# The k/q image projected behind the tail values, five more tail taps on GpSimd, q and k taps accumulated in PSUM

### What does this kernel compute?

```python
x = x + swin_block(_gn(x))            # layer 0: window attention and MLP
x = x + channel_attention(_gn(x))     # layer 1

def channel_attention(x):             # the reference's _L1_conv_ref, cut
    xn = (x - mu) / jnp.sqrt(var + 1e-05) * ln_w + ln_b          # over the channels
    qkv = dwconv(jnp.einsum('bchw,oc->bohw', xn, w_qkv), w_dw)   # 3x3, per channel
    q, k, v = split in 3, 8 heads of 24 channels
    qn, kn = q / norm(q), k / norm(k)                            # over the pixels
    attn = relu(einsum('bhcn,bhdn->bhcd', qn, kn) * temperature)
    LP = relu(v pooled to 1, 3, 5, 7 squared (48 channels each) and resized linearly)
    HP = concat(dwconv3(v[:72]), dwconv5(v[72:144]), dwconv7(v[144:192]))
    out = Ch ** -0.5 * (attn @ v) + qn * HP + LP
    return einsum('bchw,oc->bohw', out, w_proj)
```

### What does the change do?

The projections' order becomes VT, KQ, VT, KQ, Q0, K0, V0, V0, and ScalarE makes KQ products from then on. Banks for the projection stage rotate over six of the eight PSUM banks; the other two hold the running sums of the q and k taps for both halves of the image (before, the first half accumulated in the image in SBUF). VectorE's tail taps go from 25 to 22, those of ScalarE and GpSimd from 13 to 18, so that TensorE keeps 9. The first GpSimd tap is written straight into the accumulator, and TensorE's tail sums are added to it from a buffer of their own after the sixth addition. The lower parts of the second half are made one pair of taps earlier (LOWER_AT), the squares are taken up after 18 tail taps instead of 16, and the idle matmuls ahead of some steps (KEEP_CLOCK) change: the key `("bkl", 0, 0)` matched no step before, `("bkl", 0, 0, 0)` does.

```diff
--- before.py
+++ after.py
@@ -43,7 +43,7 @@
 QR, TC = HR // 2, W + 2
 SR, SC = HR + 6, W + 6
 
-V_TAPS, N_G = 25, 13
+V_TAPS, N_G = 22, 18
 NV_INNER = 4
 V_LAST1 = (V_TAPS - 2) // 2 * 2 + 1
 G_TAPS = list(range(V_TAPS, V_TAPS + N_G))
@@ -78,12 +78,12 @@
 Q0, K0, V0, VT, KQ = range(5)
 PROJ = (Q0, K0, VT, V0, KQ)
 PROJ_EARLY = [(Q0, 0), (K0, 0)]
-PROJ_LATE = [(VT, 0), (VT, 1), (Q0, 1), (K0, 1)] + [(t, hf) for t in PROJ[3:] for hf in range(2)]
-
-LOWER_AT = 2
+PROJ_LATE = [(VT, 0), (KQ, 0), (VT, 1), (KQ, 1), (Q0, 1), (K0, 1), (V0, 0), (V0, 1)]
+
+LOWER_AT = 1
 
 KEEP_CLOCK = {("gn", 0): 2, ("in", 0, 0): 4, ("bk", 0, 0): 1, ("bk", 1, 0): 5, ("gn", 1): 9, ("in2", 0, 0): 7,
-              ("bkl", 0, 0): 5, ("proj", Q0, 0): 6, ("proj", VT, 0): 8}
+              ("bkl", 0, 0, 0): 6, ("proj", Q0, 0): 6, ("proj", VT, 0): 2}
 KEEP_BEHIND_SUMS = 5
 INNER_FIRST = 2
 GRAM_INNER = (0, 1, 2)
@@ -317,7 +317,7 @@
         tail_w = sb("tail_weights", [128, 2, C], F32, l1s)
 
         edge = sb("v_edges", [128, EDGE_A + EDGE_B], F32, l1s)
-        hpt = [sb(f"hp_tail{i}", [128, HR, W], F32, l1s) for i in range(3)]
+        hpt = [sb(f"hp_tail{i}", [128, HR, W], F32, l1s) for i in range(4)]
         hp0 = sb("hp0", [128, H, W], F32, l1s)
         hpd = sb("hp0_vector", [128, H, W], F32, l1s)
 
@@ -343,7 +343,7 @@
         banks = [ctx.enter_context(nc.psum_tensor(f"bank{i}", [128, 512], F32)) for i in range(8)]
         ps = Banks(banks, [sem(f"bank{i}_full") for i in range(8)], [sem(f"bank{i}_free") for i in range(8)])
         ps.add(range(8), [("gn", 0)] + [use for step in PE_STEPS for use in step_uses(step)] + [("gn", 1)])
-        ps.add(range(8), [("in2", hf, j) for hf in range(2) for j in range(2)] + [("bkl", 0, j, kt) for j in range(2) for kt in range(2)]
+        ps.add((3, 4, 1, 7, 5, 6), [("in2", hf, j) for hf in range(2) for j in range(2)] + [("bkl", 0, j, kt) for j in range(2) for kt in range(2)]
                + [("proj", *p) for p in PROJ_EARLY] + [("bkl", 1, j, kt) for j in range(2) for kt in range(2)] + [("proj", *p) for p in PROJ_LATE])
         ps.add((3, 4, 5), [("cv", V0, 0), ("cv", V0, 1), ("cv", VT, 0)])
         ps.add((6,), [("cv", VT, 1)])
@@ -393,6 +393,7 @@
         vv_ready = sem("v_padded_ready")
         vtp_ready = sem("v_tail_ready")
         taps_q, taps_k, taps_kq = sem("q_taps"), sem("k_taps"), sem("kq_taps")
+        sums_added = sem("tail_sums_added")
         kq_started, kq_products = sem("kq_first_products"), sem("kq_products")
         products_ready, products_added = sem("tail_products"), sem("tail_products_added")
         taps_i = sem("hp_taps")
@@ -447,7 +448,7 @@
                    "wl": (c_wl, wls, wl_in[:, :, :], vec[:, V_GL:V_GL + 2])}
         HALVES = range(2)
         QT = HT // 2
-        SQUARES_AT, POOL_AT = 16, 13
+        SQUARES_AT, POOL_AT = 18, 13
         KQ_BEFORE_TAIL, KQ_BEFORE_VALUES = 7, 11
         QUARTERS_AFTER, SPLIT_IMAGE_AFTER = 5, (7, 8)
 
@@ -493,7 +494,7 @@
             sy.wait_ge(y_stored, 16 * n)
 
         N_LATE = 5
-        INV_AFTER = 4
+        INV_AFTER, SUMS_AFTER = 10, 6
 
         @block.gpsimd
         def _(gp):
@@ -577,14 +578,18 @@
                 gp.tensor_tensor(dst, dst, image(products[n % RING]), ALU.add).then_inc(taps_kq, 1)
 
             acc = hpt[2][:, :, :].rearrange("p row col -> p (row col)")
-            for n in range(len(G_TAPS)):
+            for n in range(1, len(G_TAPS)):
                 gp.wait_ge(products_ready, n + 1)
-                if n == 0:
+                if n > 1:
+                    gp.wait_ge(products_added, n - 1)
+                if n == SUMS_AFTER + 1:
+                    gp.wait_ge(sums_added, 1)
+                gp.tensor_tensor(acc, acc, products[n % RING], ALU.add).then_inc(products_added, 1)
+                if n == SUMS_AFTER:
+                    gp.wait_ge(products_added, n)
                     for i in range(2):
                         ps.wait_taken(gp, ("tt", i))
-                else:
-                    gp.wait_ge(products_added, n)
-                gp.tensor_tensor(acc, acc, products[n % RING], ALU.add).then_inc(products_added, 1)
+                    gp.tensor_tensor(acc, acc, hpt[3][:, :, :].rearrange("p row col -> p (row col)"), ALU.add).then_inc(sums_added, 1)
                 if n == INV_AFTER:
 
                     gp.wait_ge(var_ready, 15)
@@ -1163,16 +1168,6 @@
                     pix = slice(HT * hf + QT * j, HT * hf + QT * j + QT)
                     for kt, dst in enumerate((nch[:, pix], ncb[0:C1, pix])):
                         copy(dst, ps.wait_full(act, ("bkl", hf, j, kt))[0:(C0, C1)[kt], 0:QT]).then_inc(nc_ready, 1)
-            project_out(VT)
-            for t in (Q0, K0):
-                project_half(t, 1)
-            for t in PROJ[3:]:
-                project_out(t)
-
-            act.wait_ge(c_late, 16 * N_LATE)
-            copy(tail_w[C1:C0, 0, :], wps[C1:C0, 1, :]).then_inc(s_tailw, 1)
-            copy(tail_w[0:C1, 1, :], wps[0:C1, 1, :]).then_inc(s_tailw, 1)
-
             kq_made = [-2]
 
             def kq_to(count):
@@ -1189,9 +1184,19 @@
                         act.activation(image(products[n % RING]), src, ACT.Copy, scale=w).then_inc(kq_products, 1)
                     kq_made[0] += 1
 
+            project_half(KQ, 0)
+            project_out(VT)
+            project_half(KQ, 1)
             for hf in HALVES:
                 ps.wait_taken(act, ("proj", KQ, hf))
-            kq_to(6)
+            kq_to(1)
+            for n, (t, hf) in enumerate(((Q0, 1), (K0, 1), (V0, 0), (V0, 1))):
+                project_half(t, hf)
+                kq_to(2 + n)
+            act.wait_ge(c_late, 16 * N_LATE)
+            copy(tail_w[C1:C0, 0, :], wps[C1:C0, 1, :]).then_inc(s_tailw, 1)
+            copy(tail_w[0:C1, 1, :], wps[0:C1, 1, :]).then_inc(s_tailw, 1)
+            kq_to(9)
             act.wait_ge(s_zero1, ZEROED["vtp"])
             inner = slice(3, 3 + HR), slice(3, 3 + W)
             for i in range(2):
@@ -1201,24 +1206,24 @@
                     copy(vtp[0:64, 3 + HR:SR, 3:3 + W], image(bank[64:128, 0:3 * W])).then_inc(ps.freed(("cv", VT, i)), 1)
                 else:
                     copy(vtp[64:128, 0:3, 3:3 + W], image(bank[0:64, (QR - 3) * W:QR * W])).then_inc(ps.freed(("cv", VT, i)), 1)
-            kq_to(8)
+            kq_to(11)
             act.wait_ge(vtp_ready, 2)
             copy(image(tails[0:64, 0, :]), vtp[0:64, inner[0], inner[1]])
             copy(image(tails[64:128, 1, :]), vtp[64:128, inner[0], inner[1]])
             copy(q2[:, :, :], vtp[:, inner[0], inner[1]]).then_inc(vtp_ready, 1)
-            kq_to(10)
+            kq_to(14)
             def product(n):
 
                 dy, dx = divmod(G_TAPS[n], 7)
                 if n == 0:
                     for quarter in range(2):
                         ps.wait_taken(act, ("cv", VT, quarter))
-                if n < RING:
-                    act.wait_ge(taps_kq, 13 + n)
+                elif n <= RING:
+                    act.wait_ge(taps_kq, 13 + n % RING)
                 else:
-                    act.wait_ge(products_added, n - RING + 1)
+                    act.wait_ge(products_added, n - RING)
                 col = V_HP1 + G_TAPS[n]
-                act.activation(image(products[n % RING]), vtp[:, dy:dy + HR, dx:dx + W], ACT.Copy, scale=vec[:, col:col + 1]).then_inc(products_ready, 1)
+                act.activation(image(products[n % RING]) if n else hpt[2][:, :, :], vtp[:, dy:dy + HR, dx:dx + W], ACT.Copy, scale=vec[:, col:col + 1]).then_inc(products_ready, 1)
 
             made = [0]
 
@@ -1232,31 +1237,32 @@
                 bank = ps.wait_full(act, ("cv", V0, hf))
                 copy(vv[:, 2 + HR * hf:2 + HR * hf + HR, 2:2 + W], image(bank[:, :])).then_inc(vv_ready, 1)
                 copy(hpd[:, HR * hf:HR * hf + HR, :], image(bank[:, :])).then_inc(ps.freed(("cv", V0, hf)), 1)
-                kq_to(11 + hf)
+                kq_to(15 + hf)
+            products_to(2)
             affine(eb[0:C1, :, :], image(X0[0:C1, 0:HT]), 0.0, vec[0:C1, V_HB:V_HB + 1]).then_inc(eb_ready, 1)
             for i in range(2):
                 bank = ps.wait_full(act, ("tt", i))
-                copy(hpt[2][:, QR * i:QR * i + QR, :], image(bank[:, 0:QR * W])).then_inc(ps.freed(("tt", i)), 1)
+                copy(hpt[3][:, QR * i:QR * i + QR, :], image(bank[:, 0:QR * W])).then_inc(ps.freed(("tt", i)), 1)
             for j in range(4):
                 use = ("vt", j)
                 if j >= 2:
                     act.wait_ge(vtok_used, j - 1)
                 copy(vtok[:, j % 2, :], ps.wait_full(act, use)[:, 0:2 * C]).then_inc(ps.freed(use), 1)
-                kq_to(13 + j)
+                products_to(3 + j)
             square(0, Q0, taps_q, 18)
-            products_to(1)
+            products_to(8)
             square(1, K0, taps_k, 18)
-            products_to(2)
+            products_to(9)
             square(2, KQ, taps_kq, 16)
-            products_to(6)
```

(9 more changed lines are left out.)

### What does the profiler show before the change?

How to read it: one execution, slowest core, us unless ns; L and a number is a source line. 1 busy time by engine, 2 the same in 40 slices (tenths; PEclk the granted TensorE clock), 3 DMA queues, 4 the chain that set the end, 5 groups by cost and what they waited for, 6 DMA issues and landing times. The chain is left out here.

```text
span 184.2 us, 3717 instructions; the slowest of 8 cores (182.0 to 184.2 us)
## 1 busy us (share of the span) xinstructions
PE 163.4 (89%) x1384; PEld 119.6 (65%) x1384; DVE 142.8 (77%) x335; ACT 100.9 (55%) x215; POOL 77.9 (42%) x141
## 2 busy tenths in 40 slices
PE   0188989999999899999989599898999999998991
PEld 0174668789789788887779398677456833385330
DVE  0739938399997899798974936999999969999522
ACT  2156365627875869152003455369998994965300
POOL 8111699900801121004402610002999899995000
PEclk9999999999999999999999969999999999999999
DMA  5999200000000000000000000002025900000005
GB/s 165 277 313 300 69 2 4 5 0 4 0 4 4 0 0 4 0 2 0 0 0 4 0 0 0 0 20 52 16 48 133 213 8 0 0 4 0 0 0 171
DMA packets 2627, 8.38 MB, mean 45 GB/s; under 512 B 393, under 2 KB 542, under 8 KB 2610
## 3 DMA queue, kind: packets, MB, share of 16 engines
q1 hardware_dynamic: 2610, 8.15, 16.2%
HBM read 5.17 MB, written 0.79 MB: 32 GB/s over the span
## 5 line engine op out<-in xcount | busy, mean ns | idle before, releaser
L596 PE MATMUL bank<-first_constants 128*128 128x128 f32 x94 | 15.2, 321 | 8.3 <-DMA first_constants<-in_first 8.3
L596 PEld LDWEIGHTS bank<-first_constants 128*128 128x128 f32 x94 | 13.9, 230 | 8.8 <-DMA first_constants<-in_first 8.3
L577 POOL TENSOR_TENSOR image<-image,h 128x512 f32<-128x512 f32 x8 | 10.1, 1300 | 22.0 <-ACT h L1189 22.0
L526 POOL TENSOR_TENSOR rs<-ve,neg_half 128x2 f32<-128x2 f32 x12 | 8.5, 706 | 23.6 <-DVE ve L1318 23.2
L1545 DVE SCALAR_TENSOR_TENSOR bank<-vt_padded,first_constants,bank 128x512 f32<-128x512 f32 x22 | 14.8, 744 | 0.0
L1107 ACT ACTIVATE hid<-bank,bias 128x512 f32<-128x512 f32 x12 | 8.1, 685 | 8.3 <-PE bank L596 8.1
L1523 DVE SCALAR_TENSOR_TENSOR image<-raw,first_constants,image 128x512 f32<-128x512 f32 x16 | 10.9, 746 | 0.1
L577 POOL TENSOR_TENSOR image<-image,hp 128x512 f32<-128x512 f32 x8 | 10.1, 1306 | 0.0
L587 POOL TENSOR_TENSOR hp_tail<-hp_tail,h 128x512 f32<-128x512 f32 x7 | 9.2, 1313 | 0.7
L1027 ACT ACTIVATE h<-X,gnb,grs 128x512 f32<-128x512 f32 x2 | 1.5, 808 | 14.5 <-POOL gnb L519 14.5
L596 PE MATMUL bank<-both,w1s 128*128 128x512 f32 x24 | 9.3, 390 | 0.0
(11 more groups left out here) (277 smaller groups left out, 518.6 us busy)
## 6 DMA issues: line engine op xcount, KB each, us to landing
late_constants<-in_late SPq DMA_DIRECT2D x1, 996.0 KB
w_in<-in_w SPq DMA_DIRECT2D x1, 768.0 KB, 10.3
wqkv_in<-in_wqkv SPq DMA_DIRECT2D x1, 704.0 KB, 8.7
wl_in<-in_wl SPq DMA_DIRECT2D x1, 640.0 KB, 12.5
v_edges<-v_padded SPq DMA_DIRECT2D x2, 315.0 KB, 6.0
v_edges<-v_padded SPq DMA_DIRECT2D x2, 288.0 KB, 3.9
X<-in_x SPq DMA_DIRECT2D x1, 512.0 KB, 3.6
out_y<-X SPq DMA_DIRECT2D x2, 256.0 KB, 2.7
```

The lines of the kernel that those rows point to most:

```text
L526: chain.done(gp.tensor_tensor(rs[:, h, own], ve[:, h, own], neg_half[:, own], ALU.pow))
L577: gp.tensor_tensor(dst, dst, image(products[n % RING]), ALU.add).then_inc(taps_kq, 1)
L596: return pe.matmul(dst, lhsT, rhs, start=start, stop=stop, skip_group_check=True)
```

### How fast was the old version?

| | us |
|---|---|
| time, median of 3 runs | 186.08 (186.07 to 186.15) |
| the profiled execution's own time | 186.02 |
| its span, slowest core | 184.2 (cores 182.0 to 184.2) |
| TensorE (PE) busy | 163.4 (89%) |
| VectorE (DVE) busy | 142.8 (77%) |
| ScalarE (ACT) busy | 100.9 (55%) |
| GpSimd (POOL) busy | 77.9 (42%) |

### Faster or slower?

New time over old: 1.0126, so slower.

The changed kernel is slower: 188.17, 188.36 and 188.95 us, 1.0126 times the kernel before (95% interval 1.0098 to 1.0154), about 2.3 us. A fourth run, disturbed on the chip (203.68 us), is in the median of 188.66 us but not in the ratio.

A forecast was written before the change was run, and what follows sets the result against it. The prediction took VectorE to bound the kernel's second half and counted what leaves its queue: 2.0 + 1.4 + 1.0 - 1.3 = 3.1 us faster, so 183.0 us, between 181.6 and 184.9.

The forecast's parts named there:

- The step that failed: Second half, first q tap to attention weights: VectorE is busy almost without a gap and TensorE's last sums follow its end.
- The term of 1 us for a warm clock: Ahead of the first projection: six fillers in idle time keep the clock up, so the chain starts about 1 us earlier.
- The three taps, 2.0 us: VectorE's tail taps: three leave its queue at 0.67 us each, 2.0 us less.
- The wait ahead of the squares, 1.43 us: VectorE's wait before the squares: goes, with two more taps ahead and GpSimd's k/q image finished earlier; 1.4 us less.
- The charge of 1.3 us for the edge copy: ScalarE's edge-sum copy behind 14 products instead of 6: near 155.5 us, VectorE wanting it at 154; 1.3 us lost.
- 7 us sooner and 8.7 us more work: GpSimd: begins 6 to 8 us sooner, has 8.7 us more additions, ends about where it ended (168.35 us).
- The strongest way to the other side: GpSimd starts only 2 us sooner, products delay token copies, tail image 4 to 6 us late: about 188 us; slower 0.08.

### Why was the prediction wrong?

The prediction was 3.1 us faster (183.0 us); the kernel took 1.26% longer. The main cause is the assignment of PSUM banks, which the prediction gave no price. The change let the projections take turns on six banks instead of eight. So the projection of V0 (the first 128 channels of v) had to wait for a bank that VectorE empties late, and the fillers, idle matmuls that are to keep TensorE's clock up, for one that ScalarE had not yet freed. With banks chosen for each projection, and all else of the change kept, the kernel took 184.28 us, 1.06% faster than before. The banks alone turn a gain of about 2 us into a loss of 2.3.

- **The step that failed: that VectorE bounds this half of the kernel and TensorE only follows when it ends,** so that what leaves VectorE's list could be counted in full. TensorE has a chain of its own, from the projections over the convolutions of v and the edge matmuls to the gram matrix, and it was hardly shorter. In the trace of before:

```profile
125.08 4.12 PE L596 MATMUL bank<-raw_vt_quarters,diag_v 64*64 64x256 f32 x72 [0.89 <-issue]
...
142.90 0.92 PE L596 MATMUL bank<-v_tokens,pool_m 128*84 128x192 f32 x6 [0.33 <-ACT v_tokens L1030]
...
148.79 7.15 PE L596 MATMUL bank<-v_edges,diag_edges 128*64 128x512 f32 x32
...
166.21 0.69 PE L596 MATMUL bank<-qk_tokens 128*128 128x144 f32 x4 [0.22 <-ACT qk_tokens L1030]
...
168.94 1.69 PE L596 MATMUL bank<-late_constants,a 128*128 128x192 f32 x12 [0.28 <-DVE a L1596]
```

  The gram matrix was ready at 166.90 us, and VectorE read it at 167.60: 0.7 us to spare; TensorE waited 0.28 us for the weights. So VectorE could gain only 0.7 us, and beyond that no more than TensorE's chain gained. In the changed kernel that chain came later. With the banks put right, it took 54.8 us from VectorE's first tap to the gram matrix instead of 55.7, and VectorE took 57.0 us from that tap to the weights instead of 57.6, where the prediction's terms for the taps, the squares and the edge copy came to 2.1 us less. Most of that run's gain is the earlier first tap. TensorE kept so little because it now waits 1.06 us for the DMA that makes the swapped copy of V0, projected last, and 1.39 us instead of 0.33 for ScalarE's first token copy of v, with two tail products ahead of it (1.25 us).
- **What made it later.** V0's first half takes over the bank of the first half of VT (the tail channels of v), one rotation of six earlier. VectorE reads VT out of it only after six pairs of q and k taps. TensorE stopped for 2.23 us and then projected V0 mostly at the lower clock (0.63 us a matmul instead of 0.39), so that the convolutions began at 126.36 us instead of 125.08, although the projections ahead of V0 had ended at 120 us. Two tail taps fewer on TensorE gave a part back, and the token copy took it again (1.38 us of waiting instead of 0.33): the edge matmuls ended 1.75 us later (157.69 instead of 155.94). With V0 on banks that ScalarE empties at once, the idle time ahead of V0 is gone, VectorE's waits for the pooled values and ahead of the squares are gone with it, and the kernel took 186.8 us; the waits for the edge copy (1.57 us) and the gram matrix (0.41 us) stayed. The Trainium skill, page "TensorE: Matmul & The Clock Gate", section "What's actually happening", says that a hardware block sets the clock by how busy TensorE has lately been; the trace agrees in part: on five cores, the two slowest among them, the granted clock fell from 1.00 before the idle time to a mean of 0.76 to 0.81 in the stretch that holds it (119 to 126 us), and on the other three, which had lost it earlier, at the fillers, it was 1.00 through the same idle time.
- **The term of 1 us for a warm clock.** The fillers did run faster (1.60 us instead of 2.77 on the slowest core), but the term came out at 0: the first tap began at 111.35 us instead of 111.21. The fillers themselves sat behind a bank that ScalarE frees only with its third token quarter (107.72 us), so they began at 107.77 instead of 106.44. With the banks put right, the first tap came at 109.67, 1.5 us earlier than before.
- **The three taps, 2.0 us.** Right: 0.68 us each in the rows after, as before.
- **The wait ahead of the squares, 1.43 us, which was to go.** It became 0.96, with 1.24 us more ahead of the pooled values: ScalarE had to wait for the late convolutions of v. With V0's banks changed both are gone.
- **The charge of 1.3 us for the edge copy** (ScalarE's copy of the edge matmuls' sums, which VectorE waits for) **behind 14 products.** Right in size, 1.55 us, and that by luck: the prediction had the copy near 155.5 us and VectorE ready for it at 154; the copy began at 158.82 us, with the edge matmuls done at 157.69, and VectorE was ready at 158.05. With the copy moved two products forward, the changed kernel took 187.63 us, about 1.1 us less. In the rows, the tap behind the copy (1.51 us instead of 0.76) and the wait for the gram matrix (1.20 instead of 0.43) took back what the shorter wait for the copy (0.47) gave; what fell was the clamp of the weights, from 1.23 to 0.46 us.
- **GpSimd.** Its start came 7.0 us earlier (forecast 6 to 8). But ScalarE, stopped for V0, left it idle for 1.52 and 0.67 us, and it ended at 170.55 us, not where it had (168.35). The prediction's own terms, 7 us sooner and 8.7 us more work, already give about 170 us. Its last addition then met VectorE's clamp, which took 1.23 us instead of 0.23. With 17 products, and one tail tap more on TensorE, the clamp took 0.23 us again and the time stayed (188.59 us): the gram matrix came later, and TensorE had no idle time left ahead of the weights' product. What the collision costs by itself stays open.
- **The strongest way to the other side** named 188 us, by GpSimd starting only 2 us sooner. The time came near that, but by another road: GpSimd began 7 us sooner, and the tail sums were 2.2 us late, not 4 to 6.

Of the 3.1 us that the prediction summed, about 2.0 us came with the banks put right, and about 2.5 us with the edge copy earlier as well; the noise does not tell these two runs apart. VectorE's waits for the edge copy and the gram matrix add up to 1.98 and 2.15 us in them. In the first, TensorE still waited 0.61 us for the weights, whose clamp met GpSimd's last addition (1.23 us); in the second it did not wait for them on seven of the eight cores, so that there TensorE's chain, and no longer VectorE's list, sets the end. A run with TensorE's part shortened as well was not made.

### What carries over to other kernels?

When a rotation of PSUM banks gets shorter, write down for every claim who used that bank last and when that engine, in its own order of work, lets go of it: a bank emptied late by a busy engine stops TensorE, and the stop may cost the clock as well. Before summing what leaves the bounding engine, look how much later the next chain ends; a gain counts only as far as that slack goes (here 0.7 us) and as that chain gets shorter itself. And where eight cores are timed by the slowest, a stretch that may or may not lose its clock counts nearly in full, since one core is enough: with only V0's banks changed, two cores that lost it took 184.5 and 185.0 us, the six others 182.6 to 183.6.

### What did the runs show of the hardware?

A VectorE tensor_scalar from SBUF to SBUF, 128x144, took 0.23 us alone and 1.23 us when a GpSimd addition was under way; it ended at 170.64 us, 0.09 us after GpSimd's (170.55). The Trainium skill, page "SBUF — State Buffer", section "Who interferes with whom", says that VectorE, in a mode that uses two ports, contends with GpSimd for a pair that they share, and that whichever instruction issues first holds it to its end; the trace agrees, with 1.23 against 0.23 us. No trace shows which mode the clamp runs in. With the edge copy moved forward in the changed kernel, the same clamp met an addition nearer to its end: it took 0.46 us and ended 0.08 us after it.

The clock was lost in a different place on different cores of one execution: in the changed kernel core 7 shows 0.76 from 119 to 126 us and full clock from 108 to 112, core 2 the reverse (0.64 from 108 to 112 us, then 1.00). In this execution the three cores that lost it early had the attention weights at 169.4 to 170.0 us, the five that lost it late at 170.5 to 170.9 us.
